# A third weight buffer ahead, two first expert stages in a row, and a last group in three parts

**Trace summary.** One profiled execution on the slowest core, in us unless ns is written; L12 is line 12 of the kernel. 1 busy time (PEld: TensorE's weight loads), 2 busy tenths in 40 slices (PEclk: granted clock), 3 DMA queues, 4 the chain that ended last, 5 costly groups with the idle time before them and its releaser, 6 DMA issues.

```text
span 292.3 us, 6720 instructions
## 1 busy us (share of the span) xinstructions
PE 238.9 (82%) x2769; PEld 151.4 (52%) x2769; DVE 166.6 (57%) x495; ACT 102.9 (35%) x255; POOL 62.3 (21%) x78
## 2 busy tenths in 40 slices
PE   2968799999999999987899949698876566779990
PEld 2947476667777788554345434344433422433450
DVE  6885758797888977864546543535351700625302
ACT  1013636767675786724314340020301100210211
POOL 4738685759325000000200000000000000000000
PEclk9997689999999999999999975989999977999997
DMA  4569277657690000079899999999999999999906
GB/s 83 173 151 333 59 245 231 272 137 257 218 422 23 3 3 2 2 288 423 302 414 389 426 417 412 421 420 408 423 418 412 417 424 411 414 424 386 352 29 215
DMA packets 22079, 82.30 MB, mean 282 GB/s; under 512 B 2560, under 2 KB 8416, under 8 KB 17952
## 3 DMA queue, kind: packets, MB, share of 16 engines
q1 hardware_dynamic: 18192, 78.37, 68.2%
q0 software_dynamic: 2208, 2.56, 4.4%
q10 hardware_dynamic: 1648, 0.94, 1.2%
HBM read 80.09 MB, written 1.77 MB: 280 GB/s over the span
## 4 chain that ended last, share of the span: by engine, by line
DMA 45%; PE 27%; DVE 17%; ACT 5%; issue 3%; SPq 1%; DVEq 0%; ACTq 0%
DMA ring<-in_L_ffn_w_dram 44%; PE psum L493 22%; PE psum L272 5%; DVE ring L883 4%; DVE late L888 3%; ACT ring L1309 2%; DVE late L915 1%; DVE hidden L893 1%; ACT late L1318 1%; ACT ring L1296 1%; SPq L348 1%; DMA ring<-in_mask_BS_i_dram 1%; ACT combine_t L1328 1%; DVE late L961 1%; DVE late L1003 0%
## 5 line engine op out<-in xcount | busy, mean ns | idle before, releaser
L493 PE MATMUL psum<-ring 128*32 128x128 f32 (+5 forms) x908 | 65.1, 327 | 6.7 <-ACT ring L1309 2.4
L493 PE MATMUL psum<-late 128*32 128x32 f32 (+4 forms) x800 | 57.0, 290 | 15.3 <-DVE hidden L1185 10.2
L493 PEld LDWEIGHTS psum<-late 128*32 128x32 f32 (+3 forms) x800 | 40.9, 167 | 32.9 <-DVE hidden L1185 13.0
L493 PEld LDWEIGHTS psum<-ring 128*32 128x32 f32 (+3 forms) x908 | 44.7, 150 | 21.7 <-issue 8.0
L493 PE MATMUL psum<-ring,late 128*32 128x384 f32 (+2 forms) x428 | 46.5, 511 | 3.8 <-DMA ring<-in_L_ffn_w_dram 2.6
L1185 DVE TENSOR_TENSOR hidden<-hidden,psum 128x384 f32<-128x384 f32 x60 | 29.2, 549 | 27.7 <-PE psum L493 27.3
L493 PE MATMUL psum<-ring,group_slots 128*32 128x384 f32 x384 | 35.8, 525 | 8.8 <-DMA ring<-in_L_ffn_w_dram 8.1
L883 DVE SCALAR_TENSOR_TENSOR ring<-ring,late 128x512 f32<-128x512 f32 x48 | 31.1, 689 | 8.7 <-ACT ring L1309 7.7
L493 PEld LDWEIGHTS psum<-ring,late 128*32 128x32 f32 (+1 forms) x428 | 21.5, 128 | 23.7 <-issue 23.5
L1204 DVE COPY late<-psum 128x384 f32<-128x384 f32 x8 | 7.9, 983 | 45.3 <-PE psum L493 45.3
L487 POOL COPY group_slots<-slots_t 64x192 f32<-64x192 f32 (+1 forms) x16 | 5.6, 348 | 126.1 <-PE psum L493 81.3
(11 more groups left out here) (121 smaller groups left out, 223.5 us busy)
## 6 DMA issues: line engine op xcount, KB each, us to landing
ring<-in_L_ffn_w_dram SPq DMA_DIRECT2D x58, 1152.0 KB, 11.1
ring<-in_L_ffn_w_dram SPq DMA_DIRECT2D x8, 576.0 KB, 6.1
late<-in_L_ffn_w_dram SPq DMA_DIRECT2D x2, 1152.0 KB, 10.2
out_dram<-hidden SPq DMA_DIRECT2D x4, 384.0 KB, 3.8
late<-in_L_tok_tok_table_dram,late POOLq DMA_INDIRECT x16, 4.5
ring<-in_L_tok_type_table_dram SPq DMA_DIRECT2D x1, 192.0 KB, 3.1
pos_type_table<-ring SPq DMA_DIRECT2D x1, 192.0 KB, 1.9
ring<-in_L_attn_Wq_dram SPq DMA_DIRECT2D x2, 96.0 KB
```

The lines of the kernel that those rows point to most:

```text
L493: return pe.matmul(to, of, by, start=start, stop=stop, skip_group_check=True)
```

**Starting point.**

| | before |
|---|---|
| median of 3 runs | 293.93 us (292.63 to 295.63) |
| profiled execution, its time / its span | 294.04 us / 292.3 us |
| granted TensorE clock, mean | 0.94 |
| PE busy | 238.9 us (82%) |
| DVE busy | 166.6 us (57%) |
| ACT busy | 102.9 us (35%) |
| POOL busy | 62.3 us (21%) |
| DMA moved | 82.30 MB, mean 282 GB/s |
| chain that ended last | DMA 45%, PE 27%, DVE 17%, ACT 5%, issue 3% |

**Computes.**

```python
def _L0_ffn_ref(x, phi, scale, w1, b1, w2, b2):    # x (16, 128, 192), w1 (64, 192, 768), w2 (64, 768, 192)
    xn = _l2norm(x, axis=2)
    phin = scale * _l2norm(phi, axis=0)
    logits = jnp.einsum('bmd,dnp->bmnp', xn, phin)
    d = jax.nn.softmax(logits, axis=1)             # dispatch, over the tokens
    c = softmax of logits over the 64 experts      # combine
    xs = jnp.einsum('bmd,bmnp->bnpd', xn, d)       # the experts' slots
    h = jax.nn.gelu(jnp.einsum('bnpd,ndh->bnph', xs, w1) + b1, approximate=False)
    ys = jnp.einsum('bnph,nhd->bnpd', h, w2) + b2
    return jnp.einsum('bnpd,bmnp->bmd', ys, c)

h = _L0_tok_ref(x, mask, tok_table, pos_table, type_table, gamma, beta)
h = h + _L0_attn_ref(_layernorm(h), Wq, Wk, Wv, Wo)
return h + _L0_ffn_ref(_layernorm(h), phi, scale, w1, b1, w2, b2)
```

**Modification.**

- A third buffer in the scratch tensor, `ahead_next`, takes w1 of pair 9; VectorE copies it into slot 1. To make room, the intermediate `h_sb` moves into the odd rows of `combine_t`, the bias and Gelu work in place in it, and `perm` and `bb_of_row` are built after group 0's bias instead of before group 0.
- TensorE runs the first stage (product with w1) of groups 0 and 1 back to back, group 1's into banks 5 and 6; the turned logits move to banks 0 and 1.
- For the second turn of the ring SyncE loads w1 of slots 2 and 3, then w1 of slots 4 to 7, then w2 of slots 1 to 3 and 4 to 7.
- The last group's w2 comes in three parts of its depth: 3, 2 and 1 of 6 tiles.
- Five stores: the first of 384 KB is split in two.
- Three more idle products of 256 columns stand between the last chunks' turns and slots.

```diff
@@ -29,12 +29,14 @@
 W2C = 2 * KT2 * D
 SLOT = W1C + W2C
 EARLY_SLOT = 6
-LATE = 7560
+LATE = 7300
 TABLES = (8000, 128, 2)
 NB = 4
 FIRST = 3
 FILL = 3
 TINY = 1e-36
+
+PARTS = ((0, 3), (3, 5), (5, KT2))
 
 
 
@@ -82,17 +87,17 @@
         wide = wide.rearrange("p (i m) -> p i m", i=4)
         perm = perm.rearrange("p (o r) -> p o r", o=2)
 
-        weight_rows = combine_t[:, 1:B:2, :]
-        h_sb = h_sb.rearrange("p (t c) -> p t c", t=KT2)
-        h_t = h_t.rearrange("p (t e b) -> p t e b", t=KT2, e=G)
-
-        y_in = act_t[:, 0:2 * D]
-        act_t = act_t.rearrange("p (t r) -> p t r", t=KT2)
+        weight_rows = combine_t[:, 0:B:2, :]
+
+        h_sb = combine_t[:, 1:2 * KT2:2, :]
+        act_t = h_sb
         y_sb = [y_sb0, y_sb1]
         b2_rows = b2_rows[0:NE, :]
 
         ahead_w1 = late[:, 0:W1C].rearrange("p (k f) -> p k f", k=KT1)
         ahead_w2 = late[:, W1C:W1C + W2C].rearrange("p (e t d) -> p e t d", e=2, t=KT2)
+
+        ahead_next = late[:, W1C + W2C:2 * W1C + W2C].rearrange("p (k f) -> p k f", k=KT1)
 
         def w1_slot(k):
             return ring[:, k * SLOT:k * SLOT + W1C].rearrange("p (k f) -> p k f", k=KT1)
@@ -168,6 +173,7 @@
         b2_loaded = sem("b2_loaded")
         ahead_w1_loaded = sem("ahead_w1_loaded")
         ahead_w2_loaded = sem("ahead_w2_loaded")
+        ahead_next_loaded = sem("ahead_next_loaded")
         zeroed = sem("zeroed")
         consts_ready = sem("consts_ready")
         par_ready = sem("par_ready")
@@ -229,7 +235,7 @@
         group_ready = sem("group_ready")
         vec_step = sem("vec_step")
         w1_loaded = [sem(f"w1_loaded{k}") for k in range(SLOTS)]
-        w2_loaded = [[sem(f"w2_loaded{half}_{k}") for k in range(SLOTS)] for half in range(2)]
+        w2_loaded = [[sem(f"w2_loaded{half}_{k}") for k in range(SLOTS)] for half in range(len(PARTS))]
         w1_used = sem("w1_used")
         w2_used = sem("w2_used")
         h_copied = sem("h_copied")
@@ -311,6 +317,9 @@
             return (5, 6, 7, 2, 3, 5, 6, 7)[n] if g == NG - 2 else (5, 6, 7, 0, 1, 5, 6, 7)[n]
 
 
+        def h_bank(g, part):
+            return (5 if g == 1 else 0) + part
+
         def at_end(n, scalar):
             return (n % 4 < 2) == scalar
 
@@ -347,9 +356,9 @@
             def load_w2(slot, pair):
                 sp.dma_start(w2_slot(slot), w2_pairs[pair]).then_inc(w2_loaded[0][slot], 16)
 
-            def load_w2_half(slot, pair, half):
-                t = slice(half * (KT2 // 2), (half + 1) * (KT2 // 2))
-                sp.dma_start(w2_slot(slot)[:, :, t, :], w2_pairs[pair][:, :, t, :]).then_inc(w2_loaded[half][slot], 16)
+            def load_w2_part(slot, pair, part):
+                t = slice(*PARTS[part])
+                sp.dma_start(w2_slot(slot)[:, :, t, :], w2_pairs[pair][:, :, t, :]).then_inc(w2_loaded[part][slot], 16)
 
             for slot in range(EARLY_SLOT):
 
@@ -373,42 +382,63 @@
             sp.wait_ge(xs_full, NC)
             sp.dma_start(ahead_w2, w2_pairs[SLOTS]).then_inc(ahead_w2_loaded, 16)
 
-            for g in range(2, NG):
+            sp.dma_start(ahead_next, w1_pairs[SLOTS + 1]).then_inc(ahead_next_loaded, 16)
+
+
+
+            sp.wait_ge(w1_used, 1)
+            load_w1(2, SLOTS + 2)
+            load_w1(3, SLOTS + 3)
+            sp.wait_ge(w1_used, 2)
+            for slot in range(GP, SLOTS):
+                if slot > GP:
+                    sp.wait_ge(w1_loaded[slot - 3], 32)
+                load_w1(slot, SLOTS + slot)
+            sp.wait_ge(w2_used, 1)
+            for slot in range(1, GP):
+                sp.wait_ge(w1_loaded[slot + 4], 32)
+                load_w2(slot, SLOTS + slot)
+            sp.wait_ge(w2_used, 2)
+            for slot in range(GP, SLOTS):
+                sp.wait_ge(w2_loaded[0][slot - 3], 32)
+                load_w2(slot, SLOTS + slot)
+
+            for g in range(4, NG):
                 i, u = g // 2, g % 2
                 own = range(GP * u, GP * (u + 1))
                 sp.wait_ge(w1_used, g - 1)
                 for slot in own:
                     if slot >= GP * u + 3:
                         sp.wait_ge(w1_loaded[slot - 3], 16 * (i + 1))
-                    if g == 2 and slot == 0:
-                        continue
                     load_w1(slot, i * SLOTS + slot)
                 sp.wait_ge(w2_used, g - 1)
                 if g < NG - 1:
                     for slot in own:
                         sp.wait_ge(w1_loaded[slot], 16 * (i + 1))
-                        if g == 2 and slot == 0:
-                            continue
                         load_w2(slot, i * SLOTS + slot)
                 else:
-                    for half in range(2):
+                    for part in range(len(PARTS)):
                         for slot in own:
-                            if half:
-                                sp.wait_ge(w2_loaded[0][slot], 16 * (i + 1))
+                            if part == 0:
+                                sp.wait_ge(w1_loaded[slot], 16 * (i + 1))
                             else:
-                                sp.wait_ge(w1_loaded[slot], 16 * (i + 1))
-                            load_w2_half(slot, i * SLOTS + slot, half)
-
-            for half in range(2):
-                for scalar in (True, False):
-                    c = couple(4 * half + (0 if scalar else 2))
-                    if scalar:
-                        sp.wait_ge(finished, 2 * (half + 1))
-                    else:
-                        sp.wait_ge(added, (NG - 1) * NC + 2 * (half + 1))
-                    sp.dma_start(out[J * c:J * (c + 2)].rearrange("b m d -> m b d"), hidden[:, J * c:J * (c + 2), :])\
-                        .then_inc(out_stored, 16)
-            sp.wait_ge(out_stored, 16 * 4)
+                                sp.wait_ge(w2_loaded[0][slot if part == 1 else SLOTS - 1], 16 * (i + 1))
+                            load_w2_part(slot, i * SLOTS + slot, part)
+
+            for n in range(2):
+                sp.wait_ge(finished, n + 1)
+                c = couple(n)
+                sp.dma_start(out[J * c:J * (c + 1)].rearrange("b m d -> m b d"), hidden[:, J * c:J * (c + 1), :])\
+                    .then_inc(out_stored, 16)
+            for half, scalar in ((0, False), (1, True), (1, False)):
+                c = couple(4 * half + (0 if scalar else 2))
+                if scalar:
+                    sp.wait_ge(finished, 2 * (half + 1))
+                else:
+                    sp.wait_ge(added, (NG - 1) * NC + 2 * (half + 1))
+                sp.dma_start(out[J * c:J * (c + 2)].rearrange("b m d -> m b d"), hidden[:, J * c:J * (c + 2), :])\
+                    .then_inc(out_stored, 16)
+            sp.wait_ge(out_stored, 16 * 5)
 
         @block.gpsimd
         def _(pool):
@@ -726,9 +756,12 @@
             turn_xn(LAST)
             keep_busy(3, 2 * P)
             logits(LAST)
+            keep_busy(0, 2 * P)
             turn_dispatch(LAST - 1)
+            keep_busy(0, 2 * P)
             slots(LAST - 1)
             turn_dispatch(LAST)
+            keep_busy(0, 2 * P)
             slots(LAST)
             keep_busy(0, 2 * P)
 
@@ -736,7 +769,7 @@
             def turn_logits():
                 pe.wait_ge(stashed, NC)
                 for c in range(NC):
-                    ins = turn(pe, psum[:, 5 + c // 4, (c % 4) * P:(c % 4 + 1) * P], combine_t[:, J * c, :], P)
+                    ins = turn(pe, psum[:, c // 4, (c % 4) * P:(c % 4 + 1) * P], combine_t[:, J * c, :], P)
                 ins.then_inc(logits_turned, 1)
 
             def turn_combine():
@@ -790,6 +823,25 @@
                     ins = mm(psum[:, 4, e * D:(e + 1) * D], expert_rows[0:NE, :], b2_rows, e == 0, False)
                 ins.then_inc(b2_added, 1)
 
+            def first_stage(g):
+                i, u = g // 2, g % 2
+                pe.wait_ge(group_ready, 2 * (g + 1))
+                if g == 0:
+                    pe.wait_ge(last_placed, 2)
+                if g == SOFT + 1:
+
+                    pe.wait_ge(log_c_ready, 1)
+                for k in range(GP):
+                    pe.wait_ge(w1_loaded[GP * u + k], 16 * (i + 1))
+                for kt in range(KT1):
+                    for part in range(2):
+                        for k in range(GP):
+                            ins = mm(psum[32 * k:32 * k + 32, h_bank(g, part), 0:F // 2], group_slots[:, u, kt, k, :],
+                                     w1_slot(GP * u + k)[:, kt, part * (F // 2):(part + 1) * (F // 2)],
+                                     kt == 0, kt == KT1 - 1)
+                ins.then_inc(w1_used, 1)
+
+            first_stage(0)
             for g in range(NG):
                 i, u = g // 2, g % 2
                 if g == NG - 1:
@@ -836,12 +883,13 @@
                     pe.wait_ge(y_ready, g)
                 add_b2(g)
                 for t in range(KT2):
-                    if t == KT2 // 2 and g == NG - 1:
```

(86 more changed lines are left out.)

**Predicted.** The prediction took the stream of expert weights to bound the kernel from about 127 us on; 1.7 - 0.3 + 0.3 + 0.2 = 1.9 us of gain takes 293.9 to 292.0 us, range 290.0 to 294.0 us.

**Outcome.** The kernel now needs 1.1% less time.

The changed kernel takes 290.68 us (median of four runs, 290.06 to 292.3) against 294.3 us for the kernel before beside it (292.63 to 295.63): a ratio of 0.9889, 95% interval 0.984 to 0.9939. In a second series it took 289.92 us, a ratio of 0.9828 (0.9782 to 0.9874). The forecast was 292.0 us in a range of 290.0 to 294.0. Every ratio compares the kernel with the kernel before in the same series and leaves out executions that ran over 1.5% above the fastest of their kernel, such as 3 of 25 of the kernel before (296.09 to 297.06 us).

A forecast was written before the change was run, and what follows sets the result against it.

The forecast's parts named there:

- all the rest together: Idle products, last w2 in parts and smaller first store: -0.3, +0.3 and +0.2 us of gain.
- the refilled seam: From 141 to 147 us the stream runs thin; nearly all of about 1.7 us comes back, inherited by all groups behind.
- The idle products: Three added ahead of the last slots, mostly hidden in waits for VectorE and ScalarE; charged 0.3 us, buying nothing.
- The last w2 in three parts: At the end, 0.7 us of products wait for the last transfer, not 2.14; gain capped at 0.4 us, booked 0.3.
- Short rows: Last group's rows of 1536 and 768 bytes: 0.5 to 1.5 us more stream, of which the shorter rest hides 1.4.
- The stores: At the kernel's end, a smaller first store starts sooner: a gain of 0.2 us.

The follow-up runs named there:

- the tail alone: The kernel before with only the last group's w2 in three parts and the five new stores: 293.93 us, ratio 1.0029.
- the filler: The whole change plus four idle products of 512 columns ahead of the first products of groups 4 and 6: 290.51 us, ratio 0.9866 to the kernel before.

**Why the prediction was right, and where its sum was not.**

The prediction was that the stream of expert weights bounds the kernel from about 127 us on, and that the change refills a hole in that stream where the front part hands over to the experts. That was to bring 1.7 us, and all the rest together 0.2 us: 292.0 us. The kernel took 290.68 us against 294.3 (ratio 0.9889, 0.984 to 0.9939), and 289.92 us in a second series (0.9828, 0.9782 to 0.9874). The direction and the cause held; the sum of 1.9 us was too small against 3.3 to 5.1.

**The main cause, shown: the refilled seam.** With the third buffer, the two first products in a row and the new load order alone, the kernel took 292.23 us, a ratio of 0.9927 (0.9893 to 0.9961), or 2.1 us. Before, the stream ran at 270 and 272 GB/s from 143 to 147 us; with the seam alone at 440 and 392. All later groups inherit the gain: from the end of group 0's first product to the start of group 6's, which waits for its w1 in every profile, it took 100.14, 101.07 and 101.12 us in three profiles of the old seam and 98.79 to 99.73 us in seven of the new one, 1.5 us less by the means (100.8 and 99.3). The forecast of 1.7 us, worked out from the missing bytes, was sized well.

**The order on TensorE is needed; the buffer behind the new load order loses without it.** With everything of the change in place but group 1's first product back behind group 0's second, the kernel took 295.68 us, a ratio of 1.0057 (1.0023 to 1.009). The stream moved 9 GB/s from 151 to 155 us, and SyncE's queue stood 11.8 us before the load of w1 that group 1's first product releases, instead of 2.2 us. From 149 to 160 us the stream lacks 2.4 MB against 417 GB/s, or 5.7 us, and the kernel took 5.8 us more than the whole change in the same series. In the new load order everything else waits behind that load, also the w2 that group 0's second product had released by 151 us. So the run shows that this order of loads needs the two first products in a row; whether the buffer with the old order of loads, or the product order without the buffer, would gain was not run. The prediction named the three together and did not see that two without the third lose time.

**The idle products: charged 0.3 us, cost nothing where they stand; their net effect is open.** From the last step ahead of them, the transposes for the last chunk's logits, to the end of group 0's first product it took 10.01 us before and 10.02 us after, and 10.01 us with the whole change but the idle products taken out. They fit wholly into waits for VectorE and ScalarE, where the prediction had said most of them would. Yet without them the whole change took 291.5 us, ratio 0.9933 (0.9896 to 0.9971). That is above both series of the whole change, though the interval overlaps the first. The profiles show no effect near them: the clock is 1.00 there with and without. The difference shows in the front, ahead of their place: group 0's first product ended at 142.50 to 144.29 us in five profiles without them and at 141.71 to 142.94 us in six with them. It arises ahead of the last chunk's transposes, where no instruction of the change stands, so it may be chance; no run here settles it.

**The last w2 in three parts: right in the trace, too small to see in the whole time.** The prediction capped the gain at 0.4 us by TensorE's own chain and booked 0.3 us. In the kernel after, the wait of 0.42 us for the last half is gone. With halves in the whole change a wait of 0.24 us was back, and the stretch from the last group's first product to the permutation took 13.48 instead of 13.17 us; with the seam alone, with halves too, the wait was 0.80 us. The whole time with halves (ratio 0.9911, 0.9878 to 0.9944) does not tell the two apart. In the kernel before, the parts and the stores did nothing (1.0029, 0.9989 to 1.0069); there TensorE took the same 13.17 us with parts and, in the repeated profile, with halves.

**Short rows do slow the stream, by little.** With rows of 1536 and 768 bytes the kernel after moved 310 GB/s from 272 to 274 us at a DMA share of 1.02, and four other profiles of the new seam with three parts moved 317 to 344 GB/s near the end of their streams, at shares of 1.01 to 1.04. With halves (rows of 2304 bytes) it was 355 to 387 GB/s at shares of 1.00 to 1.05 in three profiles, and 417 GB/s in the middle of the stage. The Trainium skill, "DMA: Bandwidth & Descriptors", section Specifications, gives 512 bytes as the minimum transfer for line rate; by that, no row here would have been too short. The trace differs (310 against 417 GB/s), and the measurement decides. It cost next to nothing here: in the kernel after, the last product took its full-speed 2.14 us with no wait for the last part, and 2.23 and 2.36 us in two other profiles.

**The stores: small, as booked.** The first profile of the changed kernel took 8.49 us from the first addition to the end against 7.61 before, which looked like a cost of the fifth store. That did not repeat: with five stores six more profiles took 7.18 to 7.67 us, with four stores four profiles took 7.61 to 7.67 us. The 0.2 us booked is of this size, but no whole time shows it.

**The term that was not in the sum: TensorE's clock outside the change.** Of the 3.6 us between the two profiled executions 2.17 us lie in the front, ahead of everything that the change adds or moves. There the time goes with the granted clock from 20 to 30 and from 30 to 40 us. The end of group 0's first product came at 143.87 and 144.29 us in two profiles with 0.83 and 0.66 (the first kernel before and the change without idle products), at 142.36 to 142.94 us in six with 0.97 to 1.00 and 0.66 to 0.68 (old and new kernels), and at 141.71 to 141.97 us in three with 1.00 and 0.83 (the kernel after among them).

A second such stretch lies ahead of the last group. After 3.7 to 7.3 us of waiting for w1, group 6's first product took 5.36 to 6.95 us instead of the 4.08 of an equal one at full clock. Where the clock stayed low for the second product too, the last group started up to 3.1 us later (23.0 to 26.1 us from group 6's first product). That second loss struck a profile of the kernel before and one of the new kernel with four stores. The Trainium skill, "TensorE: Matmul & The Clock Gate", Part 1, says that the array's clock is gated by how busy TensorE has recently been, and that the moment of the change varies from run to run. These traces agree on the second point (0.83 and 0.98 from 20 to 30 us in two profiles of one kernel). On the first they agree at group 6, but in five profiles the clock was already at 0.66 to 0.84 between 230 and 235 us, ahead of that wait. Idle products of 3.7 us ahead of group 6's first product, with 3.36 us of waiting left behind them, did not bring a gain (290.51 us, ratio 0.9866, 0.9805 to 0.9928, and 5.62 us for the product).

So the step that was off is the size of the sum: it took one profile's clock in the front as fixed, and charged 0.3 us for idle products that cost nothing.

**What stays open.** The parts don't add up by themselves. The seam alone gives 2.1 us, the tail alone nothing, and the whole 3.3 to 5.1 us by its two ratios. Of the 1.1 to 2.9 us between, 0.2 to 0.8 us is the last w2 in parts behind the new seam, by the waits above. Some is the clock: over the 54 executions of the kernel before that the ratios use, 0.01 more of mean granted clock went with 1.1 to 1.3 us less time, and the nine executions of the whole change had a mean of 0.949, the ten of the seam alone 0.943. By an estimate from these numbers that is 0.7 us. Whether the change itself brings the higher clock, no run shows. The rest, between nothing and 2 us, is open; the intervals are too wide to say more, and the seam alone and the whole change were not run in one series.

**What to carry to other kernels.**

Where a stream of loads bounds a kernel, look for the windows in which it moves less than its steady rate and count the missing bytes: that is what the whole kernel can gain there, and here it was right within half a microsecond. A further buffer helps only if what waits behind it in the same queue is released in time; here the work that frees slots (the first product of the next group) had to move ahead of work that doesn't. Take the cost of added work between marks that don't move with it: the run of products here grew by 0.37 us, and the stretch around it by 0.01. Before a difference between two profiles is put down to a change, split both at marks outside the change, and run the old kernel again: here a front with the same instructions differed by over 2 us.

**What the runs showed of the hardware.**

- One kernel's executions spread by about 4 us, and the short ones go with a high mean granted clock (the kernel before in one series: 291.34 us at 0.955, 295.44 us at 0.931).
- Loads from HBM with rows of 1536 and 768 bytes moved 310 GB/s at a DMA share of 1.02, with rows of 2304 bytes 355 GB/s at the same share, whole w2 and w1 loads 417 GB/s at 1.01.
- Group 6's first product ran at a low clock in every profile (5.36 to 6.95 us instead of 4.08), after 3.7 to 7.3 us of waiting for w1 (3.36 us with the filler).
